# A graph attention layer: GpSimd issues the gathers of the edge stage in another order

### What does this kernel compute?

```python
h = jnp.maximum(_layernorm(x, axis=-1), 0.0)
# edges: the 25,000 given ones and one self loop per node
xp = (h @ W).reshape(n, H, HD)                        # H = 8, HD = 32
e = leaky_relu(a_src[src] + a_dst[dst], 0.2)
m = segment_max(e, dst); ex = exp(e - m[dst])
alpha = ex / (segment_sum(ex, dst)[dst] + 1e-16)
out = segment_sum(alpha[:, :, None] * xp[src], dst)
r = out.reshape(n, D) + bias + h
hn = layernorm(r) * ln_g + ln_b
return x + relu(hn @ W1 + b1) @ W2 + b2
```

### Which lines change?

In a step of GpSimd's edge loop the order of issues was: scatter, two gathers of `x` rows, gather of old state rows. Now it is: scatter, gather of old state rows, two gathers of `x` rows. All waits stay with their issue; nothing else is changed.

```diff
@@ edge stage, GpSimd's step @@
                         pool.indirect_dma_start(table, bass.IndirectOffsetOnAxis(taken[:, (e.slot_of + READS) % 4, 3:4], 0), new[:, k], None).then_inc(stored, 16)
-                    if g.live:
-                        k = g.slot(4)
-                        pool.wait_ge(idx_ready, g.n + 1)
-                        own_wait(pool)
-                        for j in range(2):
-                            pool.indirect_dma_start(xg[:, k, j], None, x, bass.IndirectOffsetOnAxis(taken[:, k, j:j + 1], 0)).then_inc(x_landed[k], 16)
                     if r.live:
                         k = r.slot(2)
                         if r.after(2):
...
                             pool.wait_ge(stored, 16 * (r.n - 1))
                             pool.wait_ge(merge, MERGE * (r.n - 2) + 1)
...
                         pool.indirect_dma_start(old[:, k], None, table, bass.IndirectOffsetOnAxis(taken[:, (r.slot_of + READS) % 4, 2:3], 0)).then_inc(old_landed[k], 16)
+                    if g.live:
+                        k = g.slot(4)
+                        pool.wait_ge(idx_ready, g.n + 1)
+                        own_wait(pool)
+                        for j in range(2):
+                            pool.indirect_dma_start(xg[:, k, j], None, x, bass.IndirectOffsetOnAxis(taken[:, k, j:j + 1], 0)).then_inc(x_landed[k], 16)
```

### Where does the old version spend its time?

One profiled execution on the slowest core, in us unless ns is written; L12 is line 12 of the kernel. 1 busy time (PEld: TensorE's weight loads), 2 busy tenths in 40 slices (PEclk: granted clock), 3 DMA queues, 4 the chain that ended last, 5 costly groups with the idle time before them and its releaser, 6 DMA issues.

```text
span 3726.1 us, 90780 instructions
## 1 busy us (share of the span) xinstructions
PE 3389.5 (91%) x23526; PEld 2985.9 (80%) x23526; DVE 3222.7 (86%) x11799; ACT 2078.2 (56%) x4904; POOL 2718.8 (73%) x3353
## 2 busy tenths in 40 slices
PE   3449998999998999986999999999999999999999
PEld 1127777777777777766999999999999999999998
DVE  7968999999999999986888888888888888888886
ACT  0003333333333333335777777777777777777776
POOL 0017787878787878765777777777777777777776
PEclk9999999999999999997999999999999999999999
DMA  9992222222222222223555545555554545555553
GB/s 377 427 402 74 75 77 75 77 74 77 74 77 75 76 75 77 75 65 121 154 154 157 154 152 152 152 156 154 155 157 154 153 152 152 153 156 153 157 158 108
DMA packets 207185, 525.57 MB, mean 141 GB/s; under 512 B 23718, under 2 KB 125604, under 8 KB 200868
## 3 DMA queue, kind: packets, MB, share of 16 engines
q1 hardware_dynamic: 169508, 419.02, 34.0%
q0 software_dynamic: 37632, 106.02, 9.6%
HBM read 285.71 MB, written 239.24 MB: 141 GB/s over the span
## 4 chain that ended last, share of the span: by engine, by line
PE 54%; DVE 0%; ACT 0%; DMA 0%; POOL 0%; issue 0%; POOLq 0%; DVEq 0%
PE p L994 15%; PE p L973 15%; PE p L1006 15%; PE pt L984 5%; PE pt L963 5%; DVE cT L800 0%; DMA xs<-in_x 0%; DVE sta L843 0%; DVE nT L821 0%; DVE r L839 0%; ACT cen L944 0%; DVE sta L808 0%; POOL uT L891 0%; POOLq L696 0%; ACT nT L929 0%
## 5 line engine op out<-in xcount | busy, mean ns | idle before, releaser
L896 POOL TENSOR_TENSOR xb<-xs,b2b 128x1024 f32<-128x1024 f32 x196 | 474.0, 2418 | 266.7 <-DVE y L829 266.7
L994 PE MATMUL p<-wi,cT 128*128 128x256 f32 x4704 | 607.4, 285 | 4.5 <-DVE cT L800 4.5
L973 PE MATMUL p<-w2p,uT 128*128 128x256 f32 x4704 | 605.2, 285 | 1.1 <-POOL uT L891 1.1
L489 ACT ACTIVATE hg<-xg,nmr,rstd 128x256 f32<-128x256 f32 x392 | 214.0, 593 | 678.2 <-DVE nmr L593 665.8
L1006 PE MATMUL p<-nT,w1p 128*128 128x512 f32 x2352 | 580.9, 395 | 3.1 <-DVE nT L821 3.1
L994 PEld LDWEIGHTS p<-wi,cT 128*128 128x128 f32 x4704 | 573.6, 190 | 5.2 <-DVE cT L800 5.2
L973 PEld LDWEIGHTS p<-w2p,uT 128*128 128x128 f32 x4704 | 569.4, 189 | 1.5 <-POOL uT L891 1.3
L554 PE MATMUL pG<-ident,raw 128*128 128x128 f32 x3136 | 553.7, 306 | 0.0
L891 POOL TENSOR_TENSOR uT<-up,uT 128x512 fp32r<-128x512 f32 x392 | 497.5, 1292 | 15.5 <-ACT uT L921 12.2
L1006 PEld LDWEIGHTS p<-nT,w1p 128*128 128x128 f32 x2352 | 426.2, 187 | 93.3 <-DVE nT L821 3.6
L554 PEld LDWEIGHTS pG<-ident,raw 128*128 128x128 f32 x3136 | 482.8, 194 | 18.8
(11 more groups left out here) (140 smaller groups left out, 7155.2 us busy)
## 6 DMA issues: line engine op xcount, KB each, us to landing
table<-fill SPq DMA_DIRECT2D x49, 2176.0 KB, 52.6
xs<-in_x SPq DMA_DIRECT2D x196, 512.0 KB, 3.4
msg<-table SPq DMA_DIRECT2D x196, 512.0 KB, 6.4
out<-y SPq DMA_DIRECT2D x196, 512.0 KB, 6.8
xg<-in_x,taken POOLq DMA_INDIRECT x392, 2.8
old<-table,taken POOLq DMA_INDIRECT x196
table<-new,taken POOLq DMA_INDIRECT x196, 2.6
wf<-in_L_gnn_W SPq DMA_DIRECT2D x1, 256.0 KB, 4.2
```

Of the source, the lines that this page charges most:

```text
L896: pool.tensor_tensor(xb[:, k], xs[:, k], b2b[:].rearrange("p (a n) -> p a n", a=1).broadcast_to([P, Q, D]), ALU.add).then_inc(xb_made, 1)
L973: ins = nc.tensor.matmul(p3[:, q // 2, (q % 2) * D:(q % 2 + 1) * D], uT[d][:, j, c, q * P:(q + 1) * P], w2p[e][:, c], start=(n == 0 and c ...
L994: ins = nc.tensor.matmul(p1[:, q // 2, (q % 2) * D:(q % 2 + 1) * D], cT[d][:, j, c, q * P:(q + 1) * P], wi[e][:, c], start=(n == 0 and c = ...
```

### What were the times without the change?

| what | value |
|---|---|
| time, median of 3 runs | 3725.8 us (3722.71 to 3727.59) |
| profiled execution, span | 3726.1 us |
| 260 to 1640 us (edge stage): TensorE, VectorE, GpSimd busy | 1253.33, 1273.15, 1093.75 us of 1380 |
| same stretch: granted TensorE clock, DMA share | 0.99, 0.26 |
| scatters into the table (L438): first and last start | 291.9 and 1677.8 us, 196 of them |
| scatter, from issue to landing, median | 2.6 us |
| gathers of `x` (L444), from issue to landing, median | 2.8 us |

### What was predicted before the run?

The prediction took GpSimd to bound the edge stage: a step of 6.79 us without waits plus 2.03 us of stall gives about 8.82, 1.71 over 7.11. Over 189 steps that adds 323 us; it predicted 4060 us, range 3985 to 4110.

### Did it help?

The edit cost 9.2% of the run time.

With the new order the kernel takes 4068.02 us (median of 4 runs, 4065.36 to 4070.91), against 3726.7 us for the kernel before in the same series: 1.0918 times as long, 95% interval [1.0903, 1.0934], or 341.3 us more.

The account below looks back on a forecast made before the run.

Parts of the forecast that it names:

- The main cause: Edge stage: the old-rows gather, now right behind the scatter, waits for its landing; GpSimd idles 2.03 us more a step.
- GpSimd sets the pace: Edge stage: GpSimd limits the step, 7.11 us on average; VectorE is nearly as full but waits for rstd in 44 steps.
- The doubt named with it: Edge stage: VectorE's 7 us chain is the real limit, GpSimd's stall hides, time stays at 3724 us; same 0.02.
- The size of the stall: Old-rows gather begins 2.33 us after the scatter's end, against 0.30 before: 2.03 us of idle time gained a step.
- The step that stood for one without waits: GpSimd's step from 1636.09 to 1642.88 us, before the change: 6.79 us without its waits, 0.32 under the mean.
- The sum: Edge-stage step: 6.79 + 2.03 = about 8.82 us, 1.71 more than 7.11.
- That the loop might keep such gaps: Edge loop: a little more than 323 us is lost if the loop keeps its own gaps; no size given.
- the 323 us forecast: Edge stage: 189 steps with both a scatter and x gathers, times 1.71 us, add 323 us.
- The range: Whole kernel: 3985 to 4110 us around a forecast of 4060 us.
- Its low end: 3985 us: the old-rows gather starts at the landing, 2.6 us after the scatter's start.
- The x gathers land in time: Edge stage: the x gathers, moved behind the old-rows gather, should still land before VectorE's next statistics.
- Old rows earlier bring nothing: State merge at L611: VectorE never waits for old state rows, only for TensorE, so having them earlier brings nothing.

### Why was the prediction right?

**The main cause.** The gather of old state rows has to wait until the scatter issued in the same step has landed. The new order took the two x gathers out of that gap, and GpSimd, which issues in order, stands idle for about 2.5 us in every step of the edge stage. The step grew from 7.11 to 8.86 us, and 195 x 1.75 = 341 us is the whole difference between 3726.7 and 4068.0 us. With the new order kept but the wait for the landing taken away (the gather reads rows of `x` instead of the table, so the old state is left out of the result) the kernel took 3726.1 us, 0.6 us from the time before the change. With one of the two x gathers back between scatter and old rows it took 3786.8 us, and with GpSimd's index copy and its subtraction `hdif`, 0.93 us, put there 3903.2 us. In these two and in the new order itself the gather of old rows starts 3.4 to 3.6 us after its scatter, and the loss shrinks by the work that stands in between, whatever that work is.

**GpSimd sets the pace.** This step held. VectorE waited for GpSimd's `rstd`, the factor of the layer norm, in 44 of some 165 steps before, 55.2 us in total, and in all 168 steps looked at after, 468.6 us in total. GpSimd's lead was small before, 55.2 / 165 = 0.33 us a step. The doubt named with it, that VectorE's own 7 us chain would hide the stall, fell: a step of GpSimd without waits took 6.79 of the mean 7.11 us, so no more than about 0.3 us of 2 us could be hidden.

**The size of the stall.** It was taken from the end of the stage before, where the last tiles have no x gathers left and the same pair already stood side by side with 2.33 us between them. Amid the stage it is 2.4 to 2.5 us in 161 of 168 steps, and 4.9 us in the other 7, a mean of 2.56. In the usual step this term was 0.1 to 0.15 us too small.

The step that stood for one without waits (1636.09 to 1642.88 us) was too long by as much, from `hdif` to `rstd`:

```profile
1641.12 0.72 POOL L468 TENSOR_TENSOR hdif<-hg 128x256 f32<-128x256 f32 x1
1641.95 0.73 POOL L474 TENSOR_TENSOR rstd<-ve,half 128x2 f32<-128x2 f32 x1
```

There `rstd` starts 0.83 us after `hdif`; in the new order it starts 0.68 us after it (811.29 - 810.61). And what that step had less than the mean, 0.32 us, was not all waits, as the forecast took it: about half was `hdif` itself, 0.72 us there and 0.89 on average before, which is 0.73 in the new order.

**The sum.** 6.79 us for a step without waits plus 2.03 us gave 8.82 us; the step from 803.40 to 812.22 us takes 8.82. That it fits so well is luck in part, as two errors of about 0.15 us cancel. Over the 189 steps that have x gathers the mean is 8.95 us after and 7.15 before: each fourth step after takes 9.07 us where the others take 8.76 to 8.82, and one in 25 takes 2.4 us more. (The kernel before has such a long step one in 25, too. The mean of 8.86 is over 195 steps, with the last six, which are shorter.) That the loop might keep such gaps was said, but not priced, and it is most of what separates the 323 us forecast from the 341 measured.

**The range.** Its low end does not follow from the reason given, a gather that starts at the landing, 2.6 us after the scatter's start. The model's gather starts 3.40 us after it; 0.8 us less in 189 steps gives about 3900 us and not 3985. It made no difference, as the gather starts 3.4 to 3.6 us after the scatter's start.

**The x gathers land in time.** This held for the new order: from 400 to 1900 us VectorE has no wait for `xg`. The margin isn't wide, though: the second x gather starts at 809.50 us, the statistics at 812.37, and such a gather took 2.8 us to land before, so by estimate 0.1 us is left. With the index copy and `hdif` moved up in front of the gather of old rows, where a step takes 8.00 us, VectorE waited 0.6 us for the x rows in each step.

**Old rows earlier bring nothing.** This held too. VectorE never waited for them before, and the change brought them 0.35 us nearer to their scatter (3.56 us after its start instead of 3.91) at the price of everything behind them.

On the landing the Trainium skill, "DMA: Bandwidth & Descriptors", section "Anatomy of one DMA — SWDGE (gpsimd) path", fits a DMA from GpSimd's queue as 2.0 us plus its bytes over 436 GB/s and puts most of the fixed part down to the receipt of the last write. For the scatter of 128 x 272 values of 4 bytes that is an estimate of 2.32 us; the trace has 2.6 us from the start of the issue, and it doesn't show what that time is made of. What this kernel pays is more than the landing: the gather that waited for it started 3.4 to 3.6 us after the scatter's start, 0.8 us or more after the landing. What that rest is made of is not shown.

### What carries over to other kernels?

On a queue that issues in order, the distance between a write and the read that must wait for it is a resource: put independent work there. Before an issue is moved, look for the wait that it stands in front of, and add up the work that covers it: here two gathers of 1.28 us each with their gaps covered the 2.5 us, one left a loss of 60 us and none a loss of 341 us. The drain of a software pipeline, where some of the work has run out, can show the uncovered wait already, as it did here to 0.15 us, so a profile of the kernel before can price the change.

### What did the runs show of the hardware that had not been expected?

**TensorE's clock fell, and it cost nothing.** TensorE was busy for 1253.33 of 1380 us of the edge stage before and for 1387.97 of 1720 us after. The granted clock of the stage fell from 0.99 to 0.89, and some steps ran at a mean of 0.70, but they took no longer. Single steps of the kernel after (from:to, us, TensorE busy, granted clock, DMA share, GB/s):

```profile
435.38:444.16 8.78, 6.50 (x42) 0.96 0.21 62
...
544.12:552.89 8.77, 8.77 (x47) 0.70 0.21 62
...
597.16:605.93 8.77, 6.52 (x47) 1.00 0.20 62
```

Ahead of the second of these steps TensorE stood idle from 540.7 to 543.3 us, waiting for `hdif`; in that time the granted clock fell from 1.00 (2.4 GHz) to 0.50 (1.2 GHz), and it was back at 1.00 at about 549 us. In that step TensorE is busy throughout, and the step still ends with GpSimd. VectorE waited for TensorE in 24 of 168 steps, 0.6 us at most. A slower clock in the records of a slower kernel is not by itself the cause.

**GpSimd and VectorE held each other up less.** The same instruction of VectorE, L679 (the last sum into `new`), took 0.79 us on average before and 0.39 after, with `hdif` of GpSimd going from 0.89 to 0.73. VectorE's L685, which prepares the input of `rstd`, went from 0.80 to 0.16 us. From the groups by line and the query by tile, before first:

```profile
L679 DVE TENSOR_TENSOR new<-kept,added 128x256 f32<-128x256 f32 x165 | 130.7, 792 | 0.0
...
L468 POOL TENSOR_TENSOR hdif<-hg x165: 720/952/972, 402.2 to 1576.6; 128x256 f32<-128x256 f32 x165
```

```profile
L679 DVE TENSOR_TENSOR new<-kept,added 128x256 f32<-128x256 f32 x167 | 65.2, 390 | 0.0
...
L468 POOL TENSOR_TENSOR hdif<-hg x167: 719/725/742, 407.1 to 1894.1; 128x256 f32<-128x256 f32 x167
```

The mean before hides two kinds of steps. In 117 of the 165 steps L679 and `hdif` ran at the same time, and took 0.96 us each; in 46 they did not, and took 0.39 and 0.73 us. After, `hdif` starts when VectorE has long finished L679 (807.90 to 808.29 us, against 810.61), in every step. The Trainium skill, "SBUF — State Buffer", section "SBUF: two separate sides", says that the two engines share a pair of ports as an exclusive lock; these durations agree with it, but don't show which instruction held it. L679 and L685 are the only lines of VectorE whose mean time changed by more than 0.01 us, so its busy time in the stage fell by them, from 1273 to 1142 us, though its instructions are the same.
